# Two load queues, split constants, and ScalarE's weight and expert copies at other places in a two-layer gated transformer

### What is the reference?

```python
x = x + tanh(g_xattn[0]) * xattn0(layernorm(x), ctx)      # 16 heads of 16, 77 keys, softmax
x = x + tanh(g_ffn[0])   * bitffn(layernorm(x))           # 256 -> 1024 -> 256, see below
x = x + tanh(g_xattn[1]) * xattn1(layernorm(x), ctx)      # same shape, other weights and scale
x = x + tanh(g_ffn[1])   * experts(layernorm(x))          # best of 8 experts, 256 x 256 each
# bitffn: twice a linear layer of rounded inputs (rmsnorm, then 127 / row maximum) and of
# ternary weights, scale = 1 / mean(abs(w)), clip(round(w * scale), -1, 1); a gelu between them
# experts: softmax of 8 router logits, the top expert's output times its probability
```

### What was edited?

The packed load of constants, context and key weights (`pack_a`) becomes two: the constants, and the rest. The constants and wq0 are issued by ScalarE on its own queue, everything else by SyncE. In SyncE's order w2 and wo0 come before the gates, the biases b2 and b1 before layer 1, and the small router and expert bias rows last, behind the experts. The semaphore of the five small loads becomes two, and the two of the experts' turned input become one that counts. ScalarE's program puts `query(A0[1])` ahead of the softmax of tile 0 and `weight_abs(0, ...)` behind it, the tanh of the gates behind the softmax of tile 1, `expert_high(0)` and `expert_high(1)` behind `turned(A1[0])` and `query(A1[0])`, and `key_copy` behind `ff_turned(FF[0])`. GpSimd's and TensorE's programs keep their order.

```diff
             sp.dma_start(x_in[0][:, :], x[0:P, :]).then_inc(s_x[0], 16)
-            sp.dma_start(first[:, :], pack_a).then_inc(s_first, 16)
+            sp.dma_start(first[:, CTX:PACK_A], pack_a[:, CTX:PACK_A]).then_inc(s_keys_in, 16)
             sp.dma_start(x_in[1][:, :], x[P:S, :]).then_inc(s_x[1], 16)
-            sp.dma_start(wq0_sb[:, :, :].rearrange("p c n -> p (c n)"), wq0).then_inc(s_wq0, 16)
             sp.dma_start(wv0_sb[:, :, :].rearrange("p c n -> p (c n)"), wv0).then_inc(s_wv0, 16)
             sp.dma_start(w12[:, 0, :], w1).then_inc(s_w1, 16)
+            sp.dma_start(w12[:, 1, :], w2).then_inc(s_w2, 16)
+            sp.dma_start(wo0_sb[:, :, :].rearrange("p c n -> p (c n)"), wo0).then_inc(s_wo0, 16)
             sp.dma_start(gates[:, 0:2], g_xattn.partition_broadcast(P)).then_inc(s_gates_in, 16)
             sp.dma_start(gates[:, 2:4], g_ffn.partition_broadcast(P)).then_inc(s_gates_in, 16)
-            sp.dma_start(wo0_sb[:, :, :].rearrange("p c n -> p (c n)"), wo0).then_inc(s_wo0, 16)
-            sp.dma_start(w12[:, 1, :], w2).then_inc(s_w2, 16)
+            sp.dma_start(b2_sb[:, :], b2.partition_broadcast(P)).then_inc(s_biases, 16)
+            sp.dma_start(b1_sb[:, :], b1.partition_broadcast(P)).then_inc(s_biases, 16)
             sp.dma_start(layer1_sb[:, :, :, :].rearrange("p w c n -> p (w c n)"), layer1).then_inc(s_layer1, 16)
-            sp.dma_start(b1_sb[:, :], b1.partition_broadcast(P)).then_inc(s_small, 16)
-            sp.dma_start(b2_sb[:, :], b2.partition_broadcast(P)).then_inc(s_small, 16)
-            sp.dma_start(rw_sb[:, :, :].rearrange("p c e -> p (c e)"), router_w).then_inc(s_small, 16)
-            sp.dma_start(rb_sb[:, :], router_b.rearrange("(a e) -> a e", a=1)).then_inc(s_small, 16)
-            sp.dma_start(eb_sb[:, :], expert_b).then_inc(s_small, 16)
             for c, done in enumerate((s_ew0, s_ew1)):
                 sp.dma_start(ew[:, c, :, :].rearrange("p e n -> p (e n)"), experts[c]).then_inc(done, 16)
+            sp.dma_start(rw_sb[:, :, :].rearrange("p c e -> p (c e)"), router_w).then_inc(s_rows, 16)
+            sp.dma_start(rb_sb[:, :], router_b.rearrange("(a e) -> a e", a=1)).then_inc(s_rows, 16)
+            sp.dma_start(eb_sb[:, :], expert_b).then_inc(s_rows, 16)
...
+            nc.scalar.dma_start(first[:, 0:CTX], pack_a[:, 0:CTX]).then_inc(s_consts, 16)
+            nc.scalar.dma_start(wq0_sb[:, :, :].rearrange("p c n -> p (c n)"), wq0).then_inc(s_wq0, 16)
             act.wait_ge(s_fixed, 3)
             nc.scalar.activation(table[:, 0:1], ones[:, 0:1], ACT.Exp)
-            act.wait_ge(s_first, 16)
             turned(A0[0])
+            query(A0[0])
+            turned(A0[1])
+            act.wait_ge(s_consts, 16)
             for n in range(3):
                 copy(pick[:, n * KEYS:(n + 1) * KEYS], ident[0:KEYS, 0:KEYS]).then_inc(s_pick, 1)
-            query(A0[0])
-            turned(A0[1])
+            query(A0[1])
+            soft(A0[0], 0)
+            soft(A0[0], 1)
+            value_high(0, banks[1][3])
+            soft(A0[0], 2)
+            soft(A0[0], 3)
             weight_abs(0, 0)
             weight_abs(0, 1)
-            soft(A0[0], 0)
-            soft(A0[0], 1)
-            query(A0[1])
-            soft(A0[0], 2)
-            value_high(0, banks[1][3])
-            soft(A0[0], 3)
             weight_abs(0, 2)
             weight_abs(0, 3)
-            act.wait_ge(s_gates_in, 32)
-            nc.scalar.activation(gates[:, :], gates[:, :], ACT.Tanh).then_inc(s_gate, 1)
             soft(A0[1], 0)
...
             weight_abs(1, 3)
+            act.wait_ge(s_gates_in, 32)
+            nc.scalar.activation(gates[:, :], gates[:, :], ACT.Tanh).then_inc(s_gate, 1)
             heads_turned(A0[0])
             ternary(0, 0)
...
             ternary(0, 3)
-            expert_high(0)
-            expert_high(1)
-            key_copy()
             heads_turned(A0[1])
             ff_turned(FF[0])
+            key_copy()
             nc.scalar.activation(table[:, 1:2], ones[:, 0:1], ACT.Gelu)
...
             turned(A1[0])
+            expert_high(0)
             query(A1[0])
+            expert_high(1)
             nc.scalar.activation(table[:, 2:3], ones[:, 0:1], ACT.Exp)
             soft(A1[0], 0)
```

More of the change, by code:

```diff
@@ L180, in __init__ @@
         self.s_xT_psum = sem(n + "xT_psum")
-        self.s_high = sem(n + "xT_high_ready")
-        self.s_xT = sem(n + "xT_ready")
+        self.s_xT = sem(n + "xT_steps")
         self.s_low = sem(n + "xT_low_ready")
@@ L265, in flamingo_kernel @@
         s_x = [sem(f"x_loaded{t}") for t in range(T)]
[L266 to L270, removed]
+        (s_consts, s_keys_in, s_wq0, s_wv0, s_wo0, s_w1, s_w2, s_layer1, s_ew0, s_ew1, s_gates_in, s_biases, s_rows) = (
+            sem(n) for n in ("consts_loaded", "keys_in_loaded", "wq0_loaded", "wv0_loaded", "wo0_loaded", "w1_loaded",
+                             "w2_loaded", "layer1_loaded", "experts_loaded0", "experts_loaded1", "gates_loaded",
+                             "biases_loaded", "rows_loaded"))
+        BIASES = 2 * 16
+        ROWS = 3 * 16
         s_fixed = sem("fixed_ready")
@@ L472, in router @@
                 pe.wait_ge(e.s_xT, 1)
-                pe.wait_ge(s_small, SMALL)
+                pe.wait_ge(s_rows, ROWS)
                 for c in range(C):
@@ L495, in expert_pair @@
                     if n == 0:
-                        pe.wait_ge(e.s_high, 1)
+                        pe.wait_ge(e.s_xT, 2)
                         pe.wait_ge(s_ew_high, C * (g + 1))
@@ L514, in _ @@
             keep_warm(WARM_UP, banks[0][2])
-            pe.wait_ge(s_first, 16)
+            pe.wait_ge(s_consts, 16)
             query_turn(A0[0])
+            pe.wait_ge(s_keys_in, 16)
             keys(0, [banks[1][2 + o][:, 0:KEYS] for o in range(C)])
@@ L686, in expert_turned @@
                 copy(e.xT[:, :, :].rearrange("p c s -> p (c s)"), e.banks[0][:, 0:D]).then_inc(e.s_xT, 1)
-                copy(e.xT_high[:, :, :].rearrange("p c s -> p (c s)"), e.banks[0][:, 0:D]).then_inc(e.s_high, 1)
+                copy(e.xT_high[:, :, :].rearrange("p c s -> p (c s)"), e.banks[0][:, 0:D]).then_inc(e.s_xT, 1)
             def router(e):
@@ L915, in hidden @@
                     dve.wait_ge(f.s_scale, 5)
-                    dve.wait_ge(s_small, SMALL)
+                    dve.wait_ge(s_biases, BIASES)
                 at = slice(half * HALF, (half + 1) * HALF)
@@ L973, in expert_low @@
             def expert_low(e):
-                dve.wait_ge(e.s_high, 1)
-                dve.wait_ge(e.s_xT, 1)
+                dve.wait_ge(e.s_xT, 2)
                 V.tensor_tensor(e.xT_low[:, :, :].rearrange("p c s -> p (c s)"), e.banks[0][:, 0:D],
@@ L1029, in _ @@
             norm(A0[1])
+            dve.wait_ge(s_consts, 16)
             key_blocks([banks[1][2 + o][:, 0:KEYS] for o in range(C)])
@@ L1183, in _ @@
             pool.wait_ge(s_gate, 1)
-            pool.wait_ge(s_small, SMALL)
+            pool.wait_ge(s_biases, BIASES)
             G.tensor_scalar(b2_sb[:, :], b2_sb[:, :], gates[:, 2:3], None, ALU.mult).then_inc(s_gate_b2, 1)
```

### Where does the old version spend its time?

The page is one execution under the profiler, slowest core; times in us unless marked ns, Lnnn a source line. Parts: engine busy times, 40 slices in busy tenths (PEclk is TensorE's granted clock), DMA queues, the critical chain, the costliest instruction groups (busy, mean ns, idle before and its releaser), DMA issues.

```text
span 93.0 us, 1359 instructions; the slowest of 8 cores (88.6 to 93.0 us)
## 1 busy us (share of the span) xinstructions
PE 76.7 (82%) x437; PEld 51.6 (55%) x438; DVE 63.7 (68%) x193; ACT 50.0 (54%) x116; POOL 20.7 (22%) x28
## 2 busy tenths in 40 slices
PE   5958944999899708994898987999799999699940
PEld 2247823698699505550664656987469464264410
DVE  1447941659879932899998999439843918889870
ACT  6032059658887577496585756865629851201100
POOL 0022000000042309079044000263113603800000
PEclk9999996558999996699999999999999659999999
DMA  2999505998999300000000000000000000000101
GB/s 56 207 261 270 176 7 196 379 382 276 314 278 247 148 0 0 0 0 0 0 7 0 0 0 0 0 0 0 0 7 0 0 0 0 4 0 0 56 0 56
DMA packets 2616, 7.74 MB, mean 83 GB/s; under 512 B 682, under 2 KB 1330, under 8 KB 1970
## 3 DMA queue, kind: packets, MB, share of 16 engines
q1 hardware_dynamic: 2610, 7.66, 27.0%
HBM read 7.40 MB, written 0.26 MB: 82 GB/s over the span
## 4 chain that ended last, share of the span: by engine, by line
PE 28%; DVE 24%; DMA 20%; SPq 14%; ACT 7%; issue 4%; DVEq 0%
DMA ew<-experts 20%; PE bank L503 8%; PE bank L413 5%; DVE e_acc L1012 4%; PE bank L426 3%; DVE a1t_row_max L823 3%; DVE a0t_probs L828 3%; SPq L319 3%; DVE f_hmax L923 3%; PE bank L445 3%; PE bank L398 2%; PE bank L361 2%; DVE f_hm L947 2%; ACT a0t_probs L615 2%; SPq L321 1%
## 5 line engine op out<-in xcount | busy, mean ns | idle before, releaser
L510 PE MATMUL bank<-warm 128*64 128x512 bf16 x40 | 11.8, 434 | 0.9 <-DVE minus_half L1021 0.9
L1162 POOL TENSOR_TENSOR ew_low<-ew,ew_high 128x512 f16<-128x512 f32 x8 | 9.3, 1168 | 5.8 <-ACT ew_high L600 5.8
L413 PEld LDWEIGHTS bank<-v_blocks,a0t_probsT 128*128 128x128 f32 x80 | 9.5, 192 | 0.2
L413 PE MATMUL bank<-v_blocks,a0t_probsT 128*128 128x51 f32 x80 | 9.4, 271 | 0.0
L386 PE MATMUL bank<-k_blocks,a0t_qT 128*128 128x308 f32 x16 | 6.5, 549 | 2.8 <-ACT a0t_qT L600 2.8
L510 PEld LDWEIGHTS bank<-warm 128*64 128x64 bf16 x40 | 4.3, 121 | 5.9 <-issue 2.8
L398 PE MATMUL bank<-first,a0t_probs 128*128 128x128 f32 x40 | 6.6, 314 | 1.0 <-ACT a0t_probs L615 1.0
L1012 DVE SCALAR_TENSOR_TENSOR e_acc<-bank,e_mix_w,e_acc 128x256 f32<-128x256 f32 x14 | 6.7, 481 | 1.2
L635 ACT ACTIVATE w_r<-w 128x512 f32<-128x512 f32 x8 | 4.9, 618 | 3.9 <-DMA w<-w 3.9
L398 PEld LDWEIGHTS bank<-first,a0t_probs 128*128 128x128 f32 x40 | 5.3, 164 | 1.9 <-issue 1.9
L600 ACT ACTIVATE ew<-ew 128x512 f32<-128x512 f32 x8 | 5.0, 623 | 2.3 <-DMA ew<-experts 2.3
(11 more groups left out here) (164 smaller groups left out, 160.3 us busy)
## 6 DMA issues: line engine op xcount, KB each, us to landing
w<-w SPq DMA_DIRECT2D x2, 1024.0 KB, 12.2
ew<-experts SPq DMA_DIRECT2D x2, 1024.0 KB, 18.0
layer_sb<-layer SPq DMA_DIRECT2D x1, 1024.0 KB, 17.4
b_sb<-b SPq DMA_DIRECT2D x1, 512.0 KB
first<-pack_a SPq DMA_DIRECT2D x1, 424.0 KB, 4.0
x_in<-x SPq DMA_DIRECT2D x2, 128.0 KB, 3.4
wq_sb<-wq SPq DMA_DIRECT2D x1, 256.0 KB, 4.8
wv_sb<-wv SPq DMA_DIRECT2D x1, 256.0 KB, 5.8
```

Source lines behind the costliest of these rows:

```text
L413: mm = pe.matmul(a.bank(3)[:, h * VW:(h + VH) * VW], a.probsT[:, c, :], v_blocks[a.layer][:, c, :, :].rearrange("p h w -> p (h w)"), start ...
L510: pe.matmul(bank[0:64, :], warm[:, :], warm[:, :].unsqueeze(1).to_broadcast([P, HALF // 64, 64]), start=True, stop=True)
L1162: G.tensor_tensor(ew_low[:, c, 2 * g:2 * g + 2, :].rearrange("p e n -> p (e n)"), ew[:, c, 2 * g:2 * g + 2, :].rearrange("p e n -> p (e n) ...
```

### How long did it take before?

| | |
|---|---|
| time, median of 3 (lowest to highest) | 93.51 us (92.45 to 94.91) |
| span of the profiled execution, slowest core | 93.0 us |
| spans of the 8 cores | 88.6 to 93.0 us |
| busy: PE, DVE, ACT, POOL | 76.7, 63.7, 50.0, 20.7 us |
| HBM read | 7.40 MB, nearly all in the first 34 us |
| granted TensorE clock, 12 to 18 and 18 to 24 us | 0.74, 0.69 |
| chain that ended last: largest share | DMA ew<-experts, 20% |

### What was expected?

The prediction took two ScalarE waits, in series, to hold the first half. It summed 93.5 - 5.5 + 5.1 = 93.1 us, and perhaps 1 us of TensorE clock coming back gave 92.1 us, range 89.4 to 95.6.

### What happened to the run time?

Slower: a run takes 4.0% more time than it did.

The changed kernel takes 96.35 us (median of 4, 96.19 to 96.53) against 93.65 us of the kernel before (median of 4, 92.45 to 94.91). The ratio is 1.040, with a 95% interval of 1.034 to 1.046: slower by 2.7 us, and outside the range that was forecast. Medians here are over all executions of a kernel, while a ratio and its interval leave out those in a slower state of the chip. The profiled execution took 96.44 us; its slowest core spans 94.7 us, and the eight cores 90.8 to 94.7 us.

The account below looks back on a forecast made before the run.

Parts of the forecast that it names:

- The wait itself: Layer 1, second feed forward tile: VectorE stands 5.1 us for GpSimd's power behind the expert differences, almost all on the path.
- The copies' gain: First half, second tile's heads: expert copies no longer ahead of ScalarE's head copies, where TensorE stands 2.46 us; 2.5 us gained.
- the softmax order: First softmax: second tile's query copy and the whole softmax go ahead of the w1 sums on ScalarE; estimated 3 us gained.
- The clock term: TensorE between 12 and 24 us: granted clock of 0.74 and 0.69 partly recovers as idle time goes; perhaps 1 us gained.
- the strongest counterargument: Early gains shrink to 4 us by later loads, idle TensorE at 53 us costs 1.5 us clock; 96.1 us; slower: 0.20.

### Why was the prediction wrong?

**The cause of the slowdown.** In the changed kernel GpSimd reaches the power that scales the second feed forward tile behind two expert differences, whose inputs ScalarE makes only now. VectorE stands 5.0 us for it on all eight cores. Moving only those two differences behind the power takes the changed kernel from 96.35 to 90.21 us, while moving only the copies, in the kernel before, takes that from 93.30 to 94.96 us.

**The wait itself was right.** The prediction said that the copies come back in front of GpSimd's power and that VectorE would stand 5.1 us for it, nearly all on the path; the trace has 5.03 us. GpSimd works its list strictly in order, and a long, not urgent instruction in it that waits holds back the short, urgent one: the sum was ready at 45.5 us, and the power began at 51.3 us, behind everything listed ahead of it. The Trainium skill says so in "TensorE: Matmul & The Clock Gate", section "Architectural detail: the array is 16× 32×32, not 1× 128×128": the queues of ScalarE and VectorE are strictly first in, first out, and so is that of each of GpSimd's cores. The trace agrees.

**The copies' gain was right in its direction, and larger than said.** The prediction took 2.5 us from TensorE's wait for the heads behind the expert copies. From the attention output of tile 0 to the sum of squares of tile 1 the kernel before needs 19.9 to 25.2 us, median 21.2, and the changed kernel 17.3 us on every core: 4.0 us by the medians, 4.4 us on the slowest cores. With only the copies moved it is 17.3 us on every core too, so this gain is theirs. TensorE's granted clock from 36 to 44 us was 0.83 on the slowest core before and 1.00 on that of after; how much of the gain is the clock's was not tried.

**The step that failed: the softmax order.** The prediction counted 3 us gained, because ScalarE stood 3.92 us for w1 and TensorE 2.58 us for the query copy. But the attention output of tile 0, which all of this leads to, begins no sooner: at 28.0 us on the slowest core in place of 28.1 us, and by the medians of eight cores at 26.8 us in place of 26.4 us. With only this order put back, the changed kernel takes 94.86 us, 1.5 us less; 0.8 us of that is in the softmax itself (16.1 us from the first scores to the attention output with the new order, 15.3 us with the old one, medians). Two readings were wrong.

- The rows came from one core that was not like the others. On it the first scores began at 8.6 us, against a median of 10.4, so that ScalarE came to the sums early; the wait for w1 was 3.92 us there and 1.1 to 3.1 us on the other seven, and TensorE's wait for the query copy was 2.58 us there, at most 1.03 us on the others and nothing on four of them. From the first scores to the attention output it took 19.5 us, the other seven 14.7 to 16.3 us. The changed kernel takes 15.7 to 16.8 us. So the gain was there on that one core, 3.4 us, but it only made up for the early start: on the slowest core of the changed kernel the first scores begin at 11.9 us.
- The sums were treated as work that can be put off. TensorE's program asks for all four of them before it weighs the values. Begun behind the softmax they end about 2.4 us after it, and what the earlier transposes gain is lost: from the first transpose to the sum's matmul it is 2.4 us in place of 1.1 us, in the median of eight cores.

**The clock term had the wrong sign.** The prediction gave 1 us back for the low clock between 12 and 24 us, seen on the slowest core. The clock did come back: 0.99 or more on all cores. But of the other seven cores only two had a low clock there before (0.80 and 0.82 from 12 to 18 us), and its worth is inside the 3.4 us above. The low clock behind the new wait stood only in the strongest counterargument, at 1.5 us. With TensorE's idle time there filled by 18 matmuls that nobody reads, the stretch behind it takes 11.0 us in place of 12.1, and the changed kernel 95.11 us in place of 96.35: the clock costs about 1.2 us. By the Trainium skill, "TensorE: Matmul & The Clock Gate", section "What's actually happening", this is a gate that opens and closes with the array's recent activity. The trace agrees, with a granted clock of 0.50 behind 4.38 us of idle time and of 1.00 where the fillers ran.

**The loads hardly matter.** With the whole load order put back the changed kernel takes 95.85 us (95.36 to 96.30), 0.5 us less by the medians; the changed kernel's executions of 96.19 to 96.53 us touch this interval, so not even this is shown. The loads do end sooner (at 28 us and not 33), and the experts' load, which had 20% of the chain that ended last, is no longer in it; what is left there of the loads is the first packed one, with 7%. The Trainium skill, "Trainium Kernel Development and Optimization", section "Key Constraints", has it that queues of several engines share the same 16 DMA engines, so that a second queue saves only the time of issuing. The trace agrees: on the slowest cores wq0 was issued at 1.15 us in place of 2.10, but took 6.6 us to land in place of 4.8. The split of the first load shows too: the small piece with the constants lets the first transposes start at 4.7 us in place of 6.2 us, but the key matmuls, which need the rest, start at 6.8 in place of 6.5 us (medians of eight cores).

**The sum.** Forecast: 93.5 - 5.5 + 5.1 - 1 = 92.1 us. By the medians of eight cores: nothing gained and 0.4 us lost up to the attention output of tile 0 (forecast: 3 gained), 4.0 gained by the copies (2.5), 5.0 lost by the wait (5.1), 1.2 lost by the clock behind it (1 gained). From 93.65 us this gives 96.25 us; measured were 96.35. The softmax term missed by 3.4 us and the clock term by 2.2 us, and the copies made up for 1.5 of it.

**The way to the other side.** The prediction's strongest counterargument, with 4 us of early gains and 1.5 us of low clock, came to 96.1 us, close to what was measured. Its clock term was right. Its gain was near the 3.6 us of the sum above by luck: it named late loads, which the run with the loads put back does not bear out, and kept part of a softmax gain that was not there.

### What carries over to other kernels?

When work is moved on one engine, follow its consumers on the other engines: an engine that was not touched still works its list in order, and what was finished early there may now stand in front of something urgent. Put long work that can wait behind the short powers and scales that others wait for; here that is two moved lines and 6.1 us. And take the size of a gain from several cores, measured from an event that all of them share, not from the slowest one alone: here a core that started 1.8 us early and lost 3.4 us was read as a gain of 3 us for all. Ask for each piece of "deferred" work who asks for it next and when.

### What did the runs show of the hardware?

Behind 4.38 us without a matmul, TensorE ran eight transposes in 1.54 to 1.97 us on all eight cores; with 18 matmuls that nobody reads in the gap, and 0.38 us left of it, they took 1.09 us. Nine such matmuls left 2.33 us, and this gave both: 1.91 us and a clock of 0.50 on one core, 1.09 us and a clock that stayed at 1.00 on another. The lower clock behind the 4.38 us cost 1.2 us more.

TensorE's clock also fell without such a gap. Around 74 us, with no wait between matmuls above 0.48 us in the 8 us before, five of eight cores of the changed kernel went to the lower clock (granted clock 0.72 from 72 to 78 us) and took 1.7 us longer, while three cores with the same program did not. In the one profiled execution of each kernel, five cores had this dip in the changed kernel and with the loads put back, one in the kernel before, with only the copies moved and with GpSimd's new order, three with nine matmuls that nobody reads in the idle time, and none with 18 of these or with the softmax order put back. No run shows what decides it, so a difference of a microsecond between two slowest cores can come from it alone.

Matmuls of 128x512 issued back to back at the full clock came every 0.24 us (2.13 us for nine). The mean of 0.43 us that the page gives is the length of a single one, which overlaps with the next: the page has forty of them in 11.8 us of busy time, 0.30 us each.
